# Three PSUM banks for shifts and one for side jobs in a fused attention and expert layer

**Trace summary.** The page is one execution under the profiler, slowest core; times in us unless marked ns, Lnnn a source line. Parts: engine busy times, 40 slices in busy tenths (PEclk is TensorE's granted clock), DMA queues, the critical chain, the costliest instruction groups (busy, mean ns, idle before and its releaser), DMA issues.

```text
span 2072.4 us, 43924 instructions
## 1 busy us (share of the span) xinstructions
PE 1874.9 (90%) x10244; PEld 567.7 (27%) x10244; DVE 1633.2 (79%) x2805; ACT 1474.5 (71%) x3095; POOL 1131.3 (55%) x1695
## 2 busy tenths in 40 slices
PE   5888899999999999999999999999999999999885
PEld 1122222222232222223222222222222222222232
DVE  4988987978888787888878788887878888797511
ACT  1377678777777777777777777777777777777743
POOL 2242537556473755648375573837547383764536
PEclk7599999999999999999999999999999999999997
DMA  3112221212222121212212122221211222121100
GB/s 101 45 50 74 59 75 47 84 52 66 63 58 77 46 83 51 66 60 60 76 47 82 51 61 67 58 76 45 83 51 57 73 56 76 45 80 47 39 28 15
DMA packets 120255, 125.89 MB, mean 61 GB/s; under 512 B 35196, under 2 KB 86780, under 8 KB 119932
## 3 DMA queue, kind: packets, MB, share of 16 engines
q1 hardware_dynamic: 120072, 124.18, 19.9%
HBM read 29.11 MB, written 22.02 MB: 25 GB/s over the span
## 4 chain that ended last, share of the span: by engine, by line
PE 59%; DVE 20%; issue 9%; ACT 7%; POOL 1%; DVEq 1%; DMA 1%; SPq 1%; ACTq 0%; POOLq 0%
PE o_ps L575 18%; PE score_ps L540 15%; DVE negmax L840 12%; PE side_ps L647 11%; PE shift_ps L555 5%; ACT weights L683 5%; PE side_ps L634 3%; DVE weights L848 2%; PE side_ps L616 2%; PE side_ps L604 2%; PE side_ps L639 1%; ACT tanh L768 1%; DVE roped L958 1%; DVE hidden L891 1%; PE side_ps L629 1%
## 5 line engine op out<-in xcount | busy, mean ns | idle before, releaser
L840 DVE TENSOR_REDUCE negmax<-score_ps 128x1 f32<-128x512 f32 x2048 | 1304.8, 681 | 270.8 <-PE score_ps L540 256.3
L683 ACT ACTIVATE weights<-shift_ps 128x512 f32<-128x512 f32 x2048 | 1139.9, 596 | 483.6 <-PE shift_ps L555 370.4
L540 PE MATMUL score_ps<-kt,qt 48*128 48x512 bf16 x2048 | 677.7, 394 | 75.5 <-DVE negmax L840 55.9
L555 PE MATMUL shift_ps<-qt,kt 51*128 51x512 bf16 x2048 | 694.4, 387 | 56.3 <-ACT weights L683 52.3
L575 PE MATMUL o_ps<-weights,vt 128*32 128x512 f32 x4096 | 548.3, 608 | 3.8 <-POOL weights L1037 3.4
L1037 POOL TENSOR_SCALAR weights<-weights 128x2048 f32<-128x2048 f32 x192 | 366.7, 1910 | 96.6 <-ACT weights L683 77.5
L540 PEld LDWEIGHTS score_ps<-kt,qt 48*128 48x128 bf16 x2048 | 140.7, 94 | 795.0 <-DVE negmax L840 691.4
L647 PE MATMUL side_ps<-w_sb,hidden 128*128 128x512 f32 x512 | 252.9, 620 | 2.2 <-ACT spread L717 1.3
L555 PEld LDWEIGHTS shift_ps<-qt,kt 51*128 51x128 bf16 x2048 | 155.5, 93 | 204.8 <-ACT weights L683 195.0
L717 ACT ACTIVATE spread<-side_ps,gate 128x128 f32<-128x128 f32 x512 | 159.9, 377 | 30.5 <-PE side_ps L647 23.2
L634 PE MATMUL side_ps<-x1T,w_up_sb 128*128 128x512 f32 x256 | 144.7, 651 | 1.3 <-DVE hidden L885 1.0
(11 more groups left out here) (108 smaller groups left out, 1371.8 us busy)
## 6 DMA issues: line engine op xcount, KB each, us to landing
qt<-q_parts SPq DMA_DIRECT2D x768, 32.0 KB
kt<-k_parts SPq DMA_DIRECT2D x768, 32.0 KB
o_rows<-o_sb SPq DMA_DIRECT2D x64, 256.0 KB, 2.0
swung<-turned SPq DMA_DIRECT2D x64, 128.0 KB, 2.5
heads_raw<-o_rows SPq DMA_DIRECT2D x64, 128.0 KB
inv_wide<-inv_rows SPq DMA_DIRECT2D x32, 256.0 KB, 3.2
x_in<-in_x_dram SPq DMA_DIRECT2D x16, 256.0 KB, 3.0
xn_mid<-xn_new SPq DMA_DIRECT2D x16, 256.0 KB, 3.1
```

Source lines behind the costliest of these rows:

```text
L540: pe.matmul(score_ps[:, score_bank(a, t), :], qt[a][row:row + HROWS, slot, 128 * tile:128 * tile + 128], kt[a][row:row + HROWS, slot, :], ...
L555: pe.matmul(shift_ps[:, t % 2, :], kt[a][row:row + HROWS + MROWS, slot, 128 * tile:128 * tile + 128], qt[a][row:row + HROWS + MROWS, slot, ...
L683: act.activation(weights[:, i % 8, tile, :], shift_ps[:, t % 2, :], ACT.Exp, scale=SCALE).then_inc(weighed, 1)
L840: dve.tensor_reduce(negmax[:, i // 8, tile, i % 8:i % 8 + 1], score_ps[:, score_bank(a, t), :], AX.X, ALU.max, negate=True).then_inc(max_t ...
```

**Starting point.**

| what | before |
|---|---|
| median of 3 runs | 2072.97 us (2071.58 to 2078.12) |
| profiled execution, its time | 2074.2 us |
| profiled execution, its span | 2072.4 us |
| PE busy | 1874.9 us (90%) |
| DVE busy | 1633.2 us (79%) |
| ACT busy | 1474.5 us (71%) |
| POOL busy | 1131.3 us (55%) |
| chain that ended last, by engine | PE 59%, DVE 20%, issue 9%, ACT 7% |

**Computes.**

```python
xn = layernorm(x)
out = x + attn(xn, Wqkv, Wout) + ffn(xn, ...)

def attn(x, Wqkv, Wout):            # "plain": 16 heads of 8
    q, k, v = split(x @ Wqkv.T)
    scores = q @ k.T * 8 ** -0.5
    e = exp(clip(scores - scores.max(-1), -50, 50))
    return (e / (e.sum(-1) + 1e-6)) @ v -> heads joined -> @ Wout.T

def ffn(src, ...):
    q, k, v = src @ Wq, src @ Wk_c @ Wk, src @ Wv_c @ Wv
    q, k = apply_rope(q), apply_rope(k)      # "rope": 16 heads of 8
    sa = softmax(q @ k.T * 8 ** -0.5) @ v @ Wo
    x1 = rmsnorm(src + sa, norm1_w)
    shared = swiglu(x1 @ W_shared_in) @ W_shared_out
    w = top2(softmax in the best group of experts * group probability)
    h = swiglu(x1 @ W1_shared)
    routed = sum_e (h @ W2_experts[e]) * w[:, e]
    return rmsnorm(x1 + shared + routed, norm2_w)
```

**Modification.** One PSUM bank moves from the side jobs to the shifts. The shift tile of quarter t takes one of three banks instead of one of two, so PE waits for the exponential three tiles back; a side job waits until the reader of the job before it is done, where it waited for the one before that. The tables, the quarters at which ACT and DVE read side jobs, and the order of POOL's pieces are set anew. The arithmetic of each piece stays as it is.

```diff
+SHIFT_FREED = ((-2, -1, 0), (-1, 0, -2))
...
-EVEN = [("v0", [1]), ("x1T", [3]), ("v1", [5]), ("gates", [9]), ("max_rope1", [11]), ("up0", [13]), ("down0", [17]),
-        ("up1", [21]), ("down1", [25]), ("up2", [29]), ("down2", [33]), ("up3", [37]), ("y_plain", [41]),
-        ("max_plain0", [43]), ("down3", [45]), ("shared_out", [53])]
-ODD = [("xnT", [1]), ("q_plain", [5]), ("max_plain1", [7]), ("k_plain", [9]), ("exp0", [13]),
-       ("exp1", [17]), ("exp2", [21]), ("exp3", [25]), ("exp4", [29]), ("exp5", [33]), ("exp6", [37]), ("y_rope", [41]),
-       ("max_rope0", [43]), ("exp7", [45]), ("q_rope", [53]), ("k_rope", [57])]
+EVEN = [("v0", [1]), ("x1T", [3]), ("max_rope1", [5]), ("v1", [9]), ("gates", [12]), ("up0", [13]), ("down0", [18]),
+        ("up1", [21]), ("down1", [26]), ("up2", [28]), ("down2", [33]), ("up3", [36]), ("down3", [41]),
+        ("shared_out", [45]), ("max_plain0", [49]), ("y_plain", [53])]
+ODD = [("xnT", [0]), ("q_plain", [4]), ("k_plain", [8]), ("max_plain1", [11]), ("exp0", [14]), ("exp1", [17]),
+       ("exp2", [21]), ("exp3", [25]), ("exp4", [29]), ("exp6", [33]), ("exp5", [37]), ("y_rope", [40]),
+       ("exp7", [46]), ("max_rope0", [49]), ("q_rope", [53]), ("k_rope", [56])]
...
-AT = {"merge": 40, "invert": 27, "hi0": 7, "hi1": 9, "mid0": 13, "mid1": 17, "copy1": 21, "copy0": 53, "z": 33, "shares": 34, "top": 28,
-      "square_x1": 46, "scale_x1": 55, "square_out": 6, "scale_out": 13, "stats": 44, "moments": 51, "norm": 59}
+AT = {"merge": 40, "invert": 28, "hi0": 6, "hi1": 7, "mid0": 11, "mid1": 16, "copy1": 18, "copy0": 52, "z": 33,
+      "shares": 34, "top": 25, "square_x1": 44, "scale_x1": 50, "square_out": 7, "scale_out": 15, "stats": 40,
+      "moments": 53, "norm": 59, "act_x1T": 0, "act_max_rope1": 1, "act_up": 1, "act_max_plain0": 1, "act_v": 1,
+      "act_max_plain1": 1, "act_xnT": 1, "act_q_plain": 1, "act_q_plain_2": 3, "act_k_plain": 0,
+      "act_k_plain_2": 3, "act_exp": 0, "act_max_rope0": 0, "dve_gates": 0, "dve_up": 2, "dve_down": 1,
+      "dve_y_plain": 2, "dve_shared_out": 0, "dve_q_plain": 2, "dve_k_plain": 1, "dve_y_rope": 3, "dve_job": 1,
+      "act_exp_gap": 1}
...
 def side_bank(job):
 
-    return ORDER.index(job) % 2
+    return 0
...
+def shift_bank(a, t):
+
+    return (t + 1 - a) % 3
...
-        shift_ps = ctx.enter_context(nc.psum_tensor("shift_ps", [128, 2, 512], F32))
+        shift_ps = ctx.enter_context(nc.psum_tensor("shift_ps", [128, 3, 512], F32))
...
-        side_ps = ctx.enter_context(nc.psum_tensor("side_ps", [128, 2, 512], F32))
+        side_ps = ctx.enter_context(nc.psum_tensor("side_ps", [128, 1, 512], F32))
...
-                need(pe, weighed, cnt(b, lag, 2 * UNIT, UNIT * a + t - 1))
+                need(pe, weighed, cnt(b, lag, 2 * UNIT, UNIT * a + SHIFT_FREED[a][t] if t < 3 else UNIT * a + t - 2))
...
-                pe.matmul(shift_ps[:, t % 2, :],
+                pe.matmul(shift_ps[:, shift_bank(a, t), :],
...
-                            if t == after("odd", f"exp{n}", 2 + 2 * half):
+                            if t == after("odd", f"exp{n}", AT["act_exp"]) + AT["act_exp_gap"] * half:
                                 weight_experts(b, n, half)
...
             def even(b):
                 turn(b, 0)
+                split_max(b, "max_rope1")
                 turn(b, 1)
                 square_out(b)
-                split_max(b, "max_rope1")
...
+                router(b, True)
+                third(b, 0, ROPE, 1, k_rest, k_parts)
                 third(b, 0, ROPE, 0, q_rest, q_parts)
-                third(b, 0, ROPE, 1, k_rest, k_parts)
-                router(b, True)
+                split_max(b, "max_plain0")
+                place_v(b, PLAIN)
                 divide(b, PLAIN)
-                split_max(b, "max_plain0")
...
```

More of the change, by code:

```diff
@@ L308, in layer_kernel @@
         stored = sem("stored")
-        side_full = [sem("side_full0"), sem("side_full1")]
-        side_free = [sem("side_free0"), sem("side_free1")]
+        side_full = [sem("side_full")]
+        side_free = [sem("side_free")]
         def table_rows(col, d0):
@@ L682, in weigh @@
                 act.wait_ge(shifted, cnt(b, lag, 2 * UNIT, UNIT * a + t + 1))
-                act.activation(weights[:, i % 8, tile, :], shift_ps[:, t % 2, :], ACT.Exp,
+                act.activation(weights[:, i % 8, tile, :], shift_ps[:, shift_bank(a, t), :], ACT.Exp,
                                scale=SCALE).then_inc(weighed, 1)
@@ L754, in even @@
                         scale(b, out_sb, 1, -3)
-                    if t == after("even", "x1T"):
+                    if t == after("even", "x1T", AT["act_x1T"]):
                         copy_side(b, "x1T", x1T[:, :])
-                    if t == after("even", "max_rope1", 2):
+                    if t == after("even", "max_rope1", AT["act_max_rope1"]):
                         copy_max(b, "max_rope1")
@@ L761, in even @@
                     for n in range(4):
-                        if t == after("even", f"up{n}", 3) and live(b, -2):
+                        if t == after("even", f"up{n}", AT["act_up"]) and live(b, -2):
                             full(act, b, f"up{n}")
@@ L772, in even @@
                     part(b, 0, t, "k_rope", AT["mid1"], ROPE, k_rest[:, :], k_parts, False)
-                    if t == after("even", "max_plain0", 2):
+                    if t == after("even", "max_plain0", AT["act_max_plain0"]):
                         copy_max(b, "max_plain0")
@@ L780, in even @@
                     for n in range(2):
-                        if t == after("even", f"v{n}", 2) and live(b, 0):
+                        if t == after("even", f"v{n}", AT["act_v"]) and live(b, 0):
                             for a in range(2):
@@ L790, in odd @@
                         scale(b, x1, 0, -1)
-                    if t == after("odd", "max_plain1", 2):
+                    if t == after("odd", "max_plain1", AT["act_max_plain1"]):
                         copy_max(b, "max_plain1")
-                    if t == after("odd", "xnT"):
+                    if t == after("odd", "xnT", AT["act_xnT"]):
                         copy_side(b, "xnT", xnT[:, :])
[L795 to L798, removed]
+                    part(b, 1, t, "q_plain", after("odd", "q_plain", AT["act_q_plain"]), PLAIN, bank("q_plain"), q_parts, True)
+                    part(b, 1, t, "q_plain", after("odd", "q_plain", AT["act_q_plain_2"]), PLAIN, q_rest[:, :], q_parts, False)
+                    part(b, 1, t, "k_plain", after("odd", "k_plain", AT["act_k_plain"]), PLAIN, bank("k_plain"), k_parts, True)
+                    part(b, 1, t, "k_plain", after("odd", "k_plain", AT["act_k_plain_2"]), PLAIN, k_rest[:, :], k_parts, False)
                     for n in range(8):
                         for half in range(2):
-                            if t == after("odd", f"exp{n}", 2 + 2 * half):
+                            if t == after("odd", f"exp{n}", AT["act_exp"]) + AT["act_exp_gap"] * half:
                                 weight_experts(b, n, half)
@@ L804, in odd @@
                         copy_o(b, "o_rope1")
-                    if t == after("odd", "max_rope0", 2):
+                    if t == after("odd", "max_rope0", AT["act_max_rope0"]):
                         copy_max(b, "max_rope0")
@@ L875, in even @@
                         mean_square(b, 1, -3)
-                    if t == after("even", "gates") and live(b, -2):
+                    if t == after("even", "gates", AT["dve_gates"]) and live(b, -2):
                         full(dve, b, "gates")
@@ L881, in even @@
                     for n in range(4):
-                        if t == after("even", f"up{n}", 3) and live(b, -2):
+                        if t == after("even", f"up{n}", AT["dve_up"]) and live(b, -2):
                             dve.wait_ge(tanh_done, cnt(b, -2, 4, n + 1))
@@ L887, in even @@
                                                      op1=ALU.mult).then_inc(free(f"up{n}"), 1)
-                        if t == after("even", f"down{n}", 1) and live(b, -2):
+                        if t == after("even", f"down{n}", AT["dve_down"]) and live(b, -2):
                             full(dve, b, f"down{n}")
@@ L895, in even @@
                         invert(b, PLAIN)
-                    if t == after("even", "y_plain") and live(b, -1):
+                    if t == after("even", "y_plain", AT["dve_y_plain"]) and live(b, -1):
                         dve.wait_ge(res_landed, cnt(b, -1, 16, 16))
@@ L907, in even @@
                         dve.reciprocal(share[:], total[:]).then_inc(shares_done, 1)
-                    if t == after("even", "shared_out") and live(b, -2):
+                    if t == after("even", "shared_out", AT["dve_shared_out"]) and live(b, -2):
                         need(dve, stored, cnt(b, -2, 16, 0))
@@ L935, in odd @@
                         clip(b, t // 4 - 1, t % 16 - 1)
```

(32 more changed lines are left out.)

**Forecast.** PE was taken to bound the kernel through most of a batch, with DVE close behind in the even step. From 2073 us, 30 us of gain came off and 5 us of cost went on: about 2048 us, range 2005 to 2090.

**After the run.** The kernel now needs 2.4% less time.

The changed kernel takes 2027.99 us (median, 2023.6 to 2030.97). The kernel before took 2075.55 us beside it (2071.58 to 2087.8). The ratio is 0.976, with a 95% interval of 0.973 to 0.979: 2.4% faster. The profiled execution after has a time of 2030.97 us and a span of 2028.7 us, against the span of 2072.4 us before.

What follows compares the result with a forecast made beforehand.

Steps and rivals of the forecast that it cites:

- PE's waits for the exponential go away: Before shift matmuls: the third shift bank acts on PE's waits for the exponential, about 51 us over the span.
- Two fifths of the 73 us that the change can reach are kept: Whole span: of some 73 us of PE waits about 30 us is won; DVE takes part back through row-maximum waits.
- the 22 us that were counted on from the projections: At the projections' bank: putting the projections apart acts on PE's waits there, about 22 us over the span.
- Only PE's idle time can be won: Whole batch: PE is busy 111.5 of 120 us, so only some 8 us per batch can be won.
- The single side bank costs 5 us: Side jobs: 5 us allowed for places where ACT's reads don't fit the one side bank.
- The expert stretch fits one bank with 0.2 us to spare: Expert stretch: about 2.0 us are left between products for ACT, whose reads with one exponential take 1.8 us.
- The strongest way to a slower kernel: Six of 32 side jobs per batch wait 0.5 us more, losing 48 us: about 2106 us; chance of slower 0.23.

**Why the prediction was right, and where it was not.**

The prediction was 2048 us, faster, with a range of 2005 to 2090 us; 2028 us were measured. The direction held and its mechanism held in the main; two sizes were wrong, and one step of the reasoning failed. That the number came so near is in part luck: two things stood outside the prediction's sum, 47 us of PE's busy time won before the drain and 25 us lost in the drain (the last two stretches, in which the pipeline runs empty), and they have opposite signs.

The main cause of the measured outcome is the third shift bank, on tables that let the kernel live with one side bank. With the changed kernel's tables and one side bank but only two shift banks the kernel took 2203.4 us, so the third bank is worth 175 us there. The rest costs: the new tables and orders on the old banks took 2159.6 us, 86 us more than before, and taking one of the two side banks away adds 44 us to that. 86 + 44 - 175 gives -45 us, against 47.6 us measured; since each step starts where the one before it ends, this sum is a split of the change and no check of it. Neither half works alone: the banks on the old tables took 2670.1 us.

The gain lies in the even step, the first of the two in which a batch is worked. From a score tile to the tile that opens the next step, the even step took 59.4 us before and 54.5 us after, and the odd step, which holds the expert products, 62.0 and 62.7 us (means of eight batches).

Point by point:

- *PE's waits for the exponential go away.* Right: before the shift matmuls they fell from 52.3 to 1.8 us.
- *Two fifths of the 73 us that the change can reach are kept, since the score banks stay three and DVE is nearly full; 30 us less 5 us of cost.* Right for the body: the waits for the row maximum grew from 55.9 to 78.1 us, and PE's idle time up to the drain fell by 21.9 us, near the forecast 25. Over the whole span it fell by only 6.4 us, because in the drain it grew by 15.5 us. Of the 22 us that were counted on from the projections little came: their waits for readers fell from 19.7 to 15.0 us.
- *Only PE's idle time can be won, "unless work is taken away, and none is".* This is the step that failed. PE's busy time fell by 37.3 us with the same matmuls, and that is most of the gain; per batch it went from 113.0 to 110.6 us, while the batch went from 121.5 to 117.1 us. The kernel puts a score's operands into one half of PE's rows (48 of them) and a shift's into the other (51), and the two run side by side when they start together: in the expert stretch after the change both start at 1020.30 us and the next pair at 1020.53 us, while each takes 0.38 to 0.39 us. The Trainium skill says so too ("TensorE: Matmul & The Clock Gate", Part 3: Packing small matmuls): matmuls in different row groups run concurrently. This case's rows agree, with starts 0.00 us apart. When the shift has to wait for the exponential, the pair comes apart and PE is busy longer for the same two matmuls; before the change, one shift started 1.09 us behind its score (lines below). Counted over eight batches, 138 of 1024 shift matmuls of the kernel before started more than 0.2 us later than the last score matmul ahead of them, and 26 of the changed kernel's. Taking away only the third bank from the changed kernel raised this from 26 to 233 and PE's busy time from 110.6 to 118.1 us per batch, at a mean clock of 0.99 in both. The score and the shift before the change:

```profile
1108.92 0.39 PE L540 MATMUL score_ps<-kt,qt 48*128 48x512 bf16 x1
...
1110.01 0.39 PE L555 MATMUL shift_ps<-qt,kt 51*128 51x512 bf16 x1 [0.71 <-ACT weights L683]
```

- *The single side bank costs 5 us.* Mis-sized: under the new tables with two shift banks, one side bank in place of two cost 44 us between the medians. In the profiled executions 26.6 us of it lie in the drain, where side jobs run with little attention between them, and an estimated 15 us in the body. The changed kernel's drain is 130.1 us against 104.8 us. The prediction looked only at full batches.
- *The expert stretch fits one bank with 0.2 us to spare.* Right: products start 3.99 us apart as before (3.98 us), and the second read ends at 1020.66 us, 0.18 us ahead of the next product. The waits for ACT, 14.0 us in all, lie in the drain. How tight it is was shown by reading one quarter later: 2113.6 us.
- *The tables as a term of their own* were missing beyond the projections. Reading a product in the quarter in which it is made leaves ACT idle for it: its waits for expert products grew from 23.2 us to 153.5 us. With two shift banks that idle time goes on to PE, and the expert stretch makes 3.7 of the 6.7 us that a batch loses there; with three it is hidden. GpSimd's order belongs to the layout as well: with the old order and all else changed the kernel took 2044.3 us.
- *The strongest way to a slower kernel*, a late reader of the only side bank stopping PE, is real but was kept off by the layout. On the old tables it came, with 165 us of waits before expert products alone.

What is not shown is the worth of a third shift bank on the old tables with both side banks kept: the eight banks don't hold it beside three score banks, and it wasn't tried. Nor is it shown which entries of the new tables matter, beyond the reads of the expert products and GpSimd's order.

**What to carry to other kernels.**

Price a PSUM bank by what its writer and its reader can't do without it, under the order that goes with it: here the same third bank was worth 175 us, and moving it without the new order cost about 600 us. The Trainium skill ("Perfetto Trace Analysis", Matmul Optimizations) asks that all eight banks be used; the kernels of 2028, 2160 and 2670 us all use eight, and the split between streams and the place of the readers made the difference. Where two small matmuls run side by side, a wait that parts them costs busy time as well as idle time, so don't take PE's busy time as fixed; and look at the drain separately: between two kernels that differed in the side bank alone, its loss cost 26.6 us in the drain of 134 us and an estimated 15 us in the 2066 us ahead of it.

**What the runs showed of the hardware.**

After the change PE's granted clock falls for a short time once in most batches, although the kernel is faster. Two of the eight stretches of one batch after, and inside them four short ones (columns: stretch, length, busy us of PE, its weight loads, DVE, ACT and POOL, clock, DMA share, GB/s):

```profile
925.85:940.40 14.55, 11.46 (x61) 3.16 (x58) 12.92 (x20) 8.95 (x19) 13.21 (x14) 0.93 0.27 72
940.40:954.95 14.55, 14.25 (x90) 5.35 (x90) 12.67 (x21) 12.34 (x25) 8.11 (x11) 0.95 0.18 52
```

```profile
926.00:930.00 4.00, 2.60 (x14) 0.84 (x10) 4.00 (x6) 3.27 (x10) 3.42 (x5) 1.00 0.02 8
...
934.00:936.00 2.00, 1.35 (x12) 0.21 (x10) 2.00 (x4) 1.82 (x4) 1.83 (x3) 1.00 0.67 170
936.00:938.00 2.00, 1.56 (x10) 0.68 (x14) 2.00 (x5) 1.33 (x4) 1.92 (x2) 1.00 0.51 115
...
939.00:940.00 1.00, 1.00 (x8) 0.27 (x4) 0.11 (x1) 0.00 (x0) 0.92 (x2) 0.50 0.16 38
```

PE had waited for the row maximum at the end of the odd step (busy 2.60 of 4.00 us, then 1.35 and 1.56 of 2.00); then the clock stood at 0.50, 1.2 in place of 2.4 GHz, while PE was busy all the time. The value matmuls of that moment took 1.38 us in place of 1.07 and the next product 1.98 in place of 1.13. The two stretches lose 0.07 and 0.05 of 14.55 us, an estimate of 1.7 us per batch. In a batch of before (883.3 to 1004.9 us), cut into eight in the same way, all stretches showed 1.00. That the waits brought the clock down was not tested, and how long PE is idle in all does not settle it: on the old tables with the new banks the mean granted clock was 0.882, but with the expert reads one quarter later, where PE was idle for 278.8 us of the span in place of 191.1, it was 0.978 against 0.971.
